# Passes over the experts' rows: first products two pairs, second transposes four pairs behind the row transposes, five buffers for each

## The chip, the cores and the metric

The kernel runs on one core of a Trainium2 chip. Its time is the device time of one execution in microseconds (us). The engines of the core are TensorE (PE, its weight loads PEld), VectorE (DVE), ScalarE (ACT), GpSimd (POOL) and SyncE (SP, which only issues DMAs here). A busy share is the part of a stretch in which an engine executes.

## The reference, cut to what matters

Input is `x` of 32 x 256 tokens of 256 values. A gated cross-attention comes first, then a gated feed-forward step over a mixture of experts:

```
x = x + tanh(g_xattn) * xattn(layernorm(x), ctx)
xf = layernorm(x)                                  # 8192 tokens x 256
scores = softmax(xf @ Wg.T); wk, idx = top_k(scores, 2)          # 16 experts
h[t,e] = u * silu(g),   u, g = split(xf @ W1[e])   # 256 -> 2 x 128
z = sum over the two chosen e of cw[t,e] * (h[t,e] @ W2[e])      # 128 -> 256
ys = gated(xf @ Ws1) @ Ws2                         # shared expert
x = x + tanh(g_ffn) * (z + ys)
```

The change touches only how `z` is computed.

## The kernel before

`flamingo` (L1668) runs four stages: `prepare`, `attend`, `mix` and `passes`. `mix` writes, for each token, a row of 516 floats into a scratch tensor in DRAM, sorted by its expert of pass 1: the running result (256), the normalised input of the experts (256, from column `YROW`), and the targets and weights of both choices (from `META_AT`). Slots without a token are filled with blank rows.

`passes` (L1449) goes over the sorted rows twice, once for each of the two experts of a token. One pass is 80 tiles of 128 rows, taken as 40 pairs. All tiles' expert weights lie in SBUF (`w_flat`); the place of a tile's expert is read from a table into registers (`load_weights_at`, L1579). For a pair q:

- SP loads its two tiles of 128 rows into the row tile `row[q % 10]` (L1504), after the sends from that tile are done (`scattered`, L1497). There are ten row tiles (`U = 10`).
- PE transposes the expert input (L1547, `ps_ey`), called T here. ACT copies it out as the high part (L1619), DVE subtracts for the low part (L1644): fp32 is split in two parts, and each product is three matmuls (L75 to L77).
- PE makes the first products (`hidden`, L1555, `ps_h`), called H. ACT takes Silu of the gate half (L1624), DVE multiplies by the other half and the token's weight (L1651, `a`).
- PE transposes `a` (L1564, `ps_a`), called A, and ACT and DVE split it again (L1629, L1657). PE makes the second products (`down`, L1571, `ps_z`), called D.
- DVE adds to the row tile (L1662, semaphore `final`). POOL then sends the row tile by two indirect DMAs (L1525): in pass 1 the full rows into the scratch tensor sorted for pass 2, in pass 2 the 256 result columns to `out`.

Each engine has its own program in a fixed order. `rounds` (L1475) writes out ten steps, then a loop over ten steps for the rest of the pass, and a tail. In step s PE does T of pair s, H of pair s-1, A of pair s-2, D of pair s-3; ACT and DVE follow the same scheme. All tiles between engines have two buffers. Between the passes SP waits for every send of pass 1 (L1512). During pass 1 SP also writes blank rows into the tails of the second scratch tensor, four times four tiles, after loads 10, 16, 22 and 28 (L1509 to L1511). Ahead of each pass PE runs 4 or 18 spare matmuls (`busy`, L1589).

Of the kernel before, what the change touches and what calls it, by code (L numbers as in the profile page):

```python
# [21 lines left out]
ACT = mybir.ActivationFunctionType  # L22
AX = mybir.AxisListType
F32 = mybir.dt.float32
F32R = mybir.dt.float32r
# [3 lines left out]
P = 128  # L29
B, N, D = 32, 256, 256  # L30
# [3 lines left out]
E, HID = 16, 128  # L34
# [3 lines left out]
DC = D // P  # L38
# [1410 lines left out]
def passes(nc, c):  # L1449


    U = 10
    ROUNDS = PAIRS // U
    YROW, META_AT = D, 2 * D
    with ExitStack() as ctx:
        sb, ps, sem = allocator(nc, ctx)
        row = [sb(f"prow{i}", [P, 2, ROW]) for i in range(U)]
        yT = [[sb(f"eyT{i}_{s}", [P, DC, 2 * P], F32R) for s in ("hi", "lo")] for i in range(2)]
        silu = [sb(f"silu{i}", [P, 2, HID]) for i in range(2)]
        a = [sb(f"a{i}", [P, 2, HID]) for i in range(2)]  # L1460
        aT = [[sb(f"aT{i}_{s}", [P, 2, P], F32R) for s in ("hi", "lo")] for i in range(2)]
        ps_y = [ps(f"ps_ey{i}", [P, DC, 2 * P]) for i in range(2)]
        ps_h = [ps(f"ps_h{i}", [P, 2, 2 * HID]) for i in range(2)]
# [27 lines left out]
        with nc.Block() as block:  # L1491
# [46 lines left out]
            @block.tensor  # L1538
            def _(pe):


                def transpose_rows(q, u, j):
                    pe.wait_ge(row_in[u], 32 * (j + 1))
                    wait(pe, yT_lo, q - 1)
                    for i in range(2):
                        for k in range(DC):
                            last = nc.tensor.transpose(ps_y[u % 2][:, k, i * P:(i + 1) * P],  # L1547
                                                       row[u][:, i, YROW + k * P:YROW + (k + 1) * P], c.ident[:, :])
                    last.then_inc(yT_done, 1)

                def split(at, first):

                    return (c.w_flat[:, bass.ds(at + first, D)], c.w_flat[:, bass.ds(at + (WHALF + first), D)])

                def hidden(q, p, at):  # L1555
                    pe.wait_ge(yT_lo, q + 1)
                    wait(pe, a_done, 2 * (q - 1))
                    for i in range(2):
                        token = slice(i * P, (i + 1) * P)
                        last = products(nc, ps_h[p][:, i, :], [  # L1560
                            (yT[p][0][:, k, token], yT[p][1][:, k, token], *split(at[i], k * D)) for k in range(DC)])
                    last.then_inc(h_done, 1)

                def transpose_a(q, p):  # L1564
                    pe.wait_ge(a_done, 2 * q + 2)
                    wait(pe, aT_lo, q - 1)
                    for i in range(2):
                        last = nc.tensor.transpose(ps_a[p][:, i, :], a[p][:, i, :], c.ident[:, :])  # L1568
                    last.then_inc(aT_done, 1)

                def down(q, p, at):  # L1571
                    pe.wait_ge(aT_lo, q + 1)
                    wait(pe, final, q - 1)
                    for i in range(2):
                        last = products(nc, ps_z[p][:, i, :], [
                            (aT[p][0][:, i, :], aT[p][1][:, i, :], *split(at[i], DC * D))])
                    last.then_inc(z_done, 1)

                def load_weights_at(known, q, u):  # L1579


                    _, at = nc.values_load_multi_w_load_instructions(
                        c.weights_at[0:1, bass.ds(2 * q + 2, 4)], engines=[mybir.EngineType.PE], min_val=0,
                        max_val=(E - 1) * WROW, skip_runtime_bounds_check_because="the table is made of min(., E - 1)")
                    known[u], known[u + 1] = at[0:2], at[2:4]

                for first, idle in ((0, 4), (ROUNDS, 18)):
                    exists, known = inside(first), {}
                    busy(nc, c, ps_h[0][:, :, :].rearrange("p i h -> p (i h)"), c.stats2[:, :], idle)  # L1589

                    def step(s, u, j):
                        if u == 0:
                            known.clear()
                            if exists(s - 3):
                                load_weights_at(known, s - 3, -3)
                        if u % 2 == 0:
                            load_weights_at(known, s - 1, u - 1)
                        if exists(s):
                            transpose_rows(s, u, j)
                        if exists(s - 1):  # L1600
                            hidden(s - 1, (u - 1) % 2, known[u - 1])
                        if exists(s - 2):
                            transpose_a(s - 2, u % 2)
                        if exists(s - 3):
                            down(s - 3, (u - 3) % 2, known[u - 3])

                    rounds(pe, step, first, lag=3)

            @block.scalar
            def _(act):  # L1610
                for first in (0, ROUNDS):
                    exists = inside(first)

                    def step(s, u, j):
                        if exists(s):
                            p = u % 2
                            act.wait_ge(yT_done, s + 1)
                            wait(act, h_done, s - 1)
                            nc.scalar.activation(yT[p][0][:, :, :], ps_y[p][:, :, :], ACT.Copy).then_inc(yT_hi, 1)  # L1619
                        if exists(s - 1):  # L1620
                            q, p = s - 1, (u - 1) % 2
                            act.wait_ge(h_done, q + 1)
                            wait(act, a_done, 2 * (q - 1))
                            nc.scalar.activation(silu[p][:, :, :], ps_h[p][:, :, HID:], ACT.Silu).then_inc(silu_done, 1)  # L1624
                        if exists(s - 2):
                            q, p = s - 2, u % 2
                            act.wait_ge(aT_done, q + 1)
                            wait(act, z_done, q - 1)
                            nc.scalar.activation(aT[p][0][:, :, :], ps_a[p][:, 0:2, :], ACT.Copy).then_inc(aT_hi, 1)  # L1629

                    rounds(act, step, first, lag=2)

            @block.vector
            def _(v):
                V = nc.vector
                for first, choice in ((0, 1), (ROUNDS, 0)):
                    exists = inside(first)
                    weight = META_AT + 2 + choice

                    def step(s, u, j):  # L1640
                        if exists(s):
                            p = u % 2
                            v.wait_ge(yT_hi, s + 1)
                            V.tensor_tensor(yT[p][1][:, :, :], ps_y[p][:, :, :], f32(yT[p][0][:, :, :]),  # L1644
                                            ALU.subtract).then_inc(yT_lo, 1)
                        if exists(s - 1):
                            q, p, b = s - 1, (u - 1) % 2, (u - 1) % U
                            v.wait_ge(silu_done, q + 1)
                            wait(v, aT_done, q - 1)
                            for i in range(2):  # L1650
                                V.scalar_tensor_tensor(a[p][:, i, :], ps_h[p][:, i, 0:HID],  # L1651
                                                       row[b][:, i, weight:weight + 1], silu[p][:, i, :],
                                                       ALU.mult, ALU.mult).then_inc(a_done, 1)
                        if exists(s - 2):
                            q, p = s - 2, u % 2
                            v.wait_ge(aT_hi, q + 1)
                            V.tensor_tensor(aT[p][1][:, :, :], ps_a[p][:, 0:2, :], f32(aT[p][0][:, :, :]),  # L1657
                                            ALU.subtract).then_inc(aT_lo, 1)
                        if exists(s - 3):
                            q, p, b = s - 3, (u - 3) % 2, (u - 3) % U  # L1660
# [4 lines left out]
                    rounds(v, step, first, lag=3)  # L1665


def flamingo(nc, x, xT, ctxT, g_xattn, g_ffn, WqT, Wk, Wv, Wout, bout, WgT, W1, W2, Ws1, Ws2, out, upto=9):  # L1668
# [81 lines left out]
```

## Time and profile before

| what | value |
|---|---|
| median of 3 runs | 997.89 us (995.73 to 1000.91) |
| profiled execution, time | 994.14 us |
| its span | 992.2 us |
| PE busy over the span | 919.1 us, 93% |
| DVE, ACT, POOL busy | 81%, 53%, 51% |
| pass 1, first transposes of rows | 724.21 us |
| pass 2, first transposes of rows | 862.17 us |
| last send to `out` begins | 984.25 us |

Times in the rows are counted from the span's start. PE busy is no measure of efficiency, but a stretch in which it is below 10 us in 10 has gaps in which it waited. The two passes take the last 270 of the 992 us. The runs spread over 0.5%.

### The profile page before, as it was taken

What the parts mean: (1) busy time and instruction counts of PE and PEld (TensorE: products, weight loads), DVE (VectorE), ACT (ScalarE), POOL (GpSimd) and SP (SyncE); (2) the same over time, 40 slices, a digit from 0 to 9 for tenths busy, and PEclk for the clock granted to TensorE, in tenths of its full rate; (3) what the DMA queues carried; (4) which work ended last, traced back from release to release, by engine and by line L of the source; (5) the groups of instructions that cost most, each with busy time, mean ns of one, the idle gap of its engine ahead of it and who ended that gap; (6) DMA issues with size and microseconds to landing.
All of it is one profiled execution on the core that took longest, in us unless ns stands there. A gap on an engine that the chain in (4) does not pass through costs nothing. (4 is left out here: it accounts for less than half of the span.)

```text
span 992.2 us, 21142 instructions
## 1 busy us (share of the span) xinstructions
PE 919.1 (93%) x6678; PEld 852.4 (86%) x6679; DVE 799.7 (81%) x1817; ACT 524.8 (53%) x1191; POOL 505.7 (51%) x627
## 2 busy tenths in 40 slices
PE   3799999999999999999879999998988899899994
PEld 2699999999999999998758888887778899699993
DVE  5799999999999999988658888888656767278773
ACT  6477777777777776554254445444133434144441
POOL 6645355354535445444433555555425657457765
PEclk9599999999999999999978999999899999999997
DMA  7313223322332232211161444442879999478880
GB/s 209 102 47 98 67 79 105 92 79 73 104 93 72 80 92 71 68 41 55 54 197 64 176 174 164 160 168 107 287 259 365 345 350 349 149 249 270 274 273 25
DMA packets 108327, 150.94 MB, mean 152 GB/s; under 512 B 21830, under 2 KB 72394, under 8 KB 108240
## 3 DMA queue, kind: packets, MB, share of 16 engines
q1 hardware_dynamic: 92880, 107.60, 35.5%
q0 software_dynamic: 15360, 42.24, 11.2%
q8 instruction: 48, 0.79, 0.3%
q14 instruction: 39, 0.32, 0.1%
HBM read 90.19 MB, written 65.90 MB: 157 GB/s over the span
## 5 line engine op out<-in xcount | busy, mean ns | idle before, releaser
L668 POOL TENSOR_TENSOR prob<-prob,row_sum 128x616 f32<-128x616 f32 x64 | 77.9, 1217 | 134.4 <-DVE row_sum L893 134.4
L1525 POOL DMA_INDIRECT rows_scratch<-prow x80 | 78.7, 984 | 60.3 <-DVE prow L1662 33.2
L1112 POOL DMA_INDIRECT rows_scratch<-row,slot x64 | 68.2, 1065 | 75.5 <-DVE row L1363 60.8
L1525 POOL DMA_INDIRECT out<-prow x80 | 78.7, 984 | 49.8 <-issue 26.4
L1619 ACT ACTIVATE eyT_hi<-ps_ey 128x512 fp32r<-128x512 f32 x80 | 47.9, 599 | 95.3 <-PE ps_ey L1547 95.3
L75 PE MATMUL ps_h<-w_flat,eyT_hi 128*128 x320 | 97.2, 304 | 0.0
L76 PE MATMUL ps_h<-w_flat,eyT_hi 128*128 x320 | 90.3, 282 | 0.0
L77 PE MATMUL ps_h<-w_flat,eyT_lo 128*128 x320 | 90.3, 282 | 0.0
L1644 DVE TENSOR_TENSOR eyT_lo<-ps_ey,eyT_hi 128x512 fp32r<-128x512 f32 x80 | 55.3, 691 | 41.2 <-ACT eyT_hi L1619 40.6
L75 PE MATMUL ps_s<-M_hi,xT_hi 128*128 128x308 f32 x256 | 82.0, 320 | 4.8 <-PEq L387 4.1
L1651 DVE SCALAR_TENSOR_TENSOR a<-ps_h,prow,silu 128x128 f32<-128x128 f32 x160 | 48.8, 347 | 46.5 <-ACT silu L1624 46.5
L806 ACT ACTIVATE prob<-prob,rstd 128x616 f32<-128x616 f32 x64 | 51.9, 811 | 64.6 <-DVE prob L883 64.6
L261 POOL TENSOR_TENSOR xT_lo<-xT_raw,xT_hi 128x512 fp32r<-128x512 f32 x32 | 41.2, 1286 | 87.8 <-ACT ctxb_hi L227 86.8
L232 DVE TENSOR_TENSOR PT_lo<-ps_pt,PT_hi 77x512 fp32r<-77x512 f32 x128 | 80.2, 666 | 0.0
L75 PE MATMUL ps_o<-PT_hi,V_hi 96*128 96x256 f32 x256 | 76.3, 298 | 3.4 <-DVE PT_lo L232 3.3
L76 PE MATMUL ps_s<-M_lo,xT_hi 128*128 128x308 f32 x256 | 79.1, 309 | 0.0
L77 PE MATMUL ps_s<-M_hi,xT_lo 128*128 128x308 f32 x256 | 79.0, 308 | 0.0
L75 PE MATMUL ps_o<-wo_hi,OT_hi 128*128 128x256 f32 x256 | 75.1, 293 | 1.4 <-DVE OT_lo L232 1.4
L77 PE MATMUL ps_o<-PT_hi,V_lo 96*128 96x256 f32 x256 | 73.1, 286 | 0.0
L76 PE MATMUL ps_o<-PT_lo,V_hi 96*128 96x256 f32 x256 | 73.0, 285 | 0.0
L76 PE MATMUL ps_o<-wo_lo,OT_hi 128*128 128x256 f32 x256 | 72.4, 283 | 0.0
L77 PE MATMUL ps_o<-wo_hi,OT_lo 128*128 128x256 f32 x256 | 71.8, 281 | 0.0
(268 smaller groups left out, 3369.4 us busy)
## 6 DMA issues: line engine op xcount, KB each, us to landing
prow<-rows_scratch SPq DMA_DIRECT2D x160, 258.0 KB, 3.9
rows_scratch<-blank SPq DMA_DIRECT2D x34, 258.0 KB, 4.1
xT_raw<-in_xT SPq DMA_DIRECT2D x32, 256.0 KB, 4.4
x_tok<-in_x SPq DMA_DIRECT2D x32, 256.0 KB, 3.0
x_scratch<-x_tok SPq DMA_DIRECT2D x32, 256.0 KB, 3.3
row<-x_scratch SPq DMA_DIRECT2D x16, 512.0 KB, 3.9
x_ahead<-in_x SPq DMA_DIRECT2D x26, 256.0 KB, 4.4
w_raw<-in_W SPq DMA_DIRECT2D x16, 256.0 KB, 3.5
```

What stands on the lines that cost most here:

```text
L75: nc.tensor.matmul(out, lh, rh, start=start and n == 0, stop=False)
L76: nc.tensor.matmul(out, lh, rl, start=False, stop=False)
L77: last = nc.tensor.matmul(out, ll, rh, start=False, stop=stop and n == len(pairs) - 1)
L232: nc.vector.tensor_tensor(lo, source, f32(hi), ALU.subtract).then_inc(done, 1)
L261: nc.gpsimd.tensor_tensor(a.xT[par][1][:, :, :], a.xT_raw[par][:, :, :], f32(a.xT[par][0][:, :, :]), ALU.subtract).then_inc(a.x_split, 1)
L668: nc.gpsimd.tensor_tensor(pr, pr, row_sum[i][:, :].unsqueeze(2).broadcast_to((P, H, CK)), ALU.mult).then_inc(normed, 1)
L806: nc.scalar.activation(prob[i][:, :], prob[i][:, :], ACT.Exp, scale=c.rstd1[:, bass.ds(2 * b + i, 1)]).then_inc(exp_done, 1)
L1112: pool.indirect_dma_start(c.rows1, bass.IndirectOffsetOnAxis(slot1[:, t:t + 1], 0), row[G % NX][:, i, :], None).then_inc(scattered[G % NX] ...
L1525: pool.indirect_dma_start(dram, bass.IndirectOffsetOnAxis(target, 0), row[u][:, i, 0:columns], None, bounds_check=bound, oob_is_err=False) ...
L1619: nc.scalar.activation(yT[p][0][:, :, :], ps_y[p][:, :, :], ACT.Copy).then_inc(yT_hi, 1)
L1644: V.tensor_tensor(yT[p][1][:, :, :], ps_y[p][:, :, :], f32(yT[p][0][:, :, :]), ALU.subtract).then_inc(yT_lo, 1)
L1651: V.scalar_tensor_tensor(a[p][:, i, :], ps_h[p][:, i, 0:HID], row[b][:, i, weight:weight + 1], silu[p][:, i, :], ALU.mult, ALU.mult).then_ ...
```

## The change

```diff
     U = 10
+    HIDDEN, TURN, DOWN = 2, 4, 5
+    NB = 5
...
-        yT = [[sb(f"eyT{i}_{s}", [P, DC, 2 * P], F32R) for s in ("hi", "lo")] for i in range(2)]
-        silu = [sb(f"silu{i}", [P, 2, HID]) for i in range(2)]
-        a = [sb(f"a{i}", [P, 2, HID]) for i in range(2)]
+        yT = [[sb(f"eyT{i}_{s}", [P, DC, 2 * P], F32R) for s in ("hi", "lo")] for i in range(NB)]
+        a = [sb(f"a{i}", [P, 2, HID]) for i in range(NB)]
...
-                            if exists(s - 3):
-                                load_weights_at(known, s - 3, -3)
-                        if u % 2 == 0:
-                            load_weights_at(known, s - 1, u - 1)
+                            if exists(s - DOWN):
+                                load_weights_at(known, s - DOWN - 1, -DOWN - 1)
+                                load_weights_at(known, s - TURN, -TURN)
+                        if u % 2 == 0 and exists(s - HIDDEN):
+                            load_weights_at(known, s - HIDDEN, u - HIDDEN)
                         if exists(s):
                             transpose_rows(s, u, j)
-                        if exists(s - 1):
-                            hidden(s - 1, (u - 1) % 2, known[u - 1])
-                        if exists(s - 2):
-                            transpose_a(s - 2, u % 2)
-                        if exists(s - 3):
-                            down(s - 3, (u - 3) % 2, known[u - 3])
+                        if exists(s - HIDDEN):
+                            hidden(s - HIDDEN, u - HIDDEN, known[u - HIDDEN])
+                        if exists(s - TURN):
+                            transpose_a(s - TURN, u - TURN)
+                        if exists(s - DOWN):
+                            down(s - DOWN, (u - DOWN) % 2, known[u - DOWN])
...
-                            wait(act, h_done, s - 1)
+                            wait(act, h_done, s - NB + 1)
...
-                            wait(act, a_done, 2 * (q - 1))
-                            nc.scalar.activation(silu[p][:, :, :], ps_h[p][:, :, HID:], ACT.Silu).then_inc(silu_done, 1)
+                            wait(act, aT_done, q - NB + 1)
+                            nc.scalar.activation(a[n][:, :, :], ps_h[p][:, :, HID:], ACT.Silu).then_inc(silu_done, 1)
...
-                            wait(v, aT_done, q - 1)
                             for i in range(2):
-                                V.scalar_tensor_tensor(a[p][:, i, :], ps_h[p][:, i, 0:HID],
-                                                       row[b][:, i, weight:weight + 1], silu[p][:, i, :],
+                                V.scalar_tensor_tensor(a[n][:, i, :], ps_h[p][:, i, 0:HID],
+                                                       row[b][:, i, weight:weight + 1], a[n][:, i, :],
                                                        ALU.mult, ALU.mult).then_inc(a_done, 1)
```

In step s PE now does T of pair s, H of pair s-2, A of pair s-4 and D of pair s-5. ACT and DVE take over the same distances (Silu and `a` at 2, the split of `aT` at 4, the add into the row tile at 5). `yT` and `a` have five buffers each, indexed `u % 5`; Silu writes into `a`, the `silu` tiles are gone, and DVE multiplies in place. `aT` and the PSUM tiles keep two. The waits for a free buffer look five pairs back. The tails of the loops are five steps for PE and DVE and four for ACT. The ten row tiles, the loads, the blank writes, the sends and their waits stay as they are.

## Rows read from the trace of the kernel before

**Rows 1.** Windows of 10 us: span, busy us (instructions) by engine; PE clock, DMA share, GB/s
```profile
750.00:760.00 10.00, 7.44 (x50) 7.07 (x49) 4.62 (x12) 2.58 (x6) 5.29 (x6) 0.83 1.02 341
...
830.00:840.00 10.00, 10.00 (x89) 9.87 (x88) 7.75 (x19) 4.71 (x12) 7.07 (x8) 1.00 0.99 364
...
900.00:910.00 10.00, 10.00 (x90) 10.00 (x89) 7.99 (x19) 4.92 (x12) 7.34 (x8) 1.00 0.91 272
```

**Rows 2.** Timeline of one step in pass 2: start, us, engine, line, operation
```profile
900.58 0.60 PE L1547 MATMUL ps_ey<-ident,prow 128*128 128x128 f32 x4
...
900.93 0.37 PE L75 MATMUL ps_h<-w_flat,eyT_hi 128*128 x1
...
901.13 0.28 PE L76 MATMUL ps_h<-w_flat,eyT_hi 128*128 x1
...
901.84 0.69 DVE L1644 TENSOR_TENSOR eyT_lo<-ps_ey,eyT_hi 128x512 fp32r<-128x512 f32 x1
...
903.09 0.61 DVE L1651 SCALAR_TENSOR_TENSOR a<-ps_h,prow,silu 128x128 f32<-128x128 f32 x2 [0.56 <-ACT silu L1624]
...
903.32 0.60 PE L1547 MATMUL ps_ey<-ident,prow 128*128 128x128 f32 x4
...
903.95 0.68 DVE L1662 TENSOR_TENSOR prow<-ps_z,prow 128x512 f32<-128x512 f32 x1
```

**Rows 3.** Timeline of POOL: sends of row tiles, two for each pair
```profile
737.00 0.99 POOL L1525 DMA_INDIRECT rows_scratch<-prow  x1 [0.30 <-issue]
...
904.06 0.98 POOL L1525 DMA_INDIRECT out<-prow  x1 [0.30 <-issue]
905.52 0.98 POOL L1525 DMA_INDIRECT out<-prow  x1 [0.48 <-issue]
906.81 0.98 POOL L1525 DMA_INDIRECT out<-prow  x1 [0.31 <-issue]
...
984.25 0.98 POOL L1525 DMA_INDIRECT out<-prow  x1 [0.30 <-issue]
```

**Rows 4.** Timeline of SP: the two loads of a row tile, for pairs 10, 60, 61
```profile
742.20 0.85 SPq L1504 DMA_DIRECT2D prow<-rows_scratch  x2
...
908.50 0.85 SPq L1504 DMA_DIRECT2D prow<-rows_scratch  x2
...
912.21 0.85 SPq L1504 DMA_DIRECT2D prow<-rows_scratch  x2
```

**Rows 5.** Landing of row loads, 900 to 914 and 738 to 830
```profile
DMA to landing us min/median/max: 3.3/3.6/3.9
...
DMA to landing us min/median/max: 3.2/4.7/8.0
```

**Rows 6.** Chain of waits in pass 1: start, us, what
```profile
743.09 0.92 SPq L1443
...
747.31 1.83 SPq L1501
...
855.79 2.10 DMA rows_scratch<-prow
```

**Rows 7.** Timeline of PE: row transposes of pairs 0, 2, 5, 11, 39, 40, 79
```profile
724.21 0.66 PE L1547 MATMUL ps_ey<-ident,prow 128*128 128x128 f32 x4 [1.07 <-DMA prow<-rows_scratch]
...
728.69 0.66 PE L1547 MATMUL ps_ey<-ident,prow 128*128 128x128 f32 x4 [0.27 <-DMA prow<-rows_scratch]
...
736.32 0.60 PE L1547 MATMUL ps_ey<-ident,prow 128*128 128x128 f32 x4
...
755.69 0.78 PE L1547 MATMUL ps_ey<-ident,prow 128*128 128x128 f32 x4 [1.96 <-DMA prow<-rows_scratch]
...
841.83 0.60 PE L1547 MATMUL ps_ey<-ident,prow 128*128 128x128 f32 x4
...
862.17 0.66 PE L1547 MATMUL ps_ey<-ident,prow 128*128 128x128 f32 x4 [0.71 <-DMA prow<-rows_scratch]
...
970.30 0.60 PE L1547 MATMUL ps_ey<-ident,prow 128*128 128x128 f32 x4
```

More of the change, by code:

```diff
@@ L1553, in split, with hidden @@
                     return (c.w_flat[:, bass.ds(at + first, D)], c.w_flat[:, bass.ds(at + (WHALF + first), D)])
-                def hidden(q, p, at):
+                def hidden(q, u, at):
+                    p, n = u % 2, u % NB
                     pe.wait_ge(yT_lo, q + 1)
@@ L1560, in hidden, with transpose_a @@
                         last = products(nc, ps_h[p][:, i, :], [
-                            (yT[p][0][:, k, token], yT[p][1][:, k, token], *split(at[i], k * D)) for k in range(DC)])
+                            (yT[n][0][:, k, token], yT[n][1][:, k, token], *split(at[i], k * D)) for k in range(DC)])
                     last.then_inc(h_done, 1)
-                def transpose_a(q, p):
+                def transpose_a(q, u):
+                    p, n = u % 2, u % NB
                     pe.wait_ge(a_done, 2 * q + 2)
@@ L1567, in transpose_a @@
                     for i in range(2):
-                        last = nc.tensor.transpose(ps_a[p][:, i, :], a[p][:, i, :], c.ident[:, :])
+                        last = nc.tensor.transpose(ps_a[p][:, i, :], a[n][:, i, :], c.ident[:, :])
                     last.then_inc(aT_done, 1)
@@ L1593, in step @@
                             known.clear()
-                            if exists(s - 3):
-                                load_weights_at(known, s - 3, -3)
-                        if u % 2 == 0:
-                            load_weights_at(known, s - 1, u - 1)
+                            if exists(s - DOWN):
[3 more added lines that the diff above has]
+                            load_weights_at(known, s - HIDDEN, u - HIDDEN)
                         if exists(s):
                             transpose_rows(s, u, j)
-                        if exists(s - 1):
-                            hidden(s - 1, (u - 1) % 2, known[u - 1])
-                        if exists(s - 2):
-                            transpose_a(s - 2, u % 2)
-                        if exists(s - 3):
-                            down(s - 3, (u - 3) % 2, known[u - 3])
-                    rounds(pe, step, first, lag=3)
+                        if exists(s - HIDDEN):
[4 more added lines that the diff above has]
+                            down(s - DOWN, (u - DOWN) % 2, known[u - DOWN])
+                    rounds(pe, step, first, lag=DOWN)
             @block.scalar
@@ L1615, in step @@
                         if exists(s):
-                            p = u % 2
+                            p, n = u % 2, u % NB
                             act.wait_ge(yT_done, s + 1)
-                            wait(act, h_done, s - 1)
-                            nc.scalar.activation(yT[p][0][:, :, :], ps_y[p][:, :, :], ACT.Copy).then_inc(yT_hi, 1)
-                        if exists(s - 1):
-                            q, p = s - 1, (u - 1) % 2
+                            wait(act, h_done, s - NB + 1)
+                            nc.scalar.activation(yT[n][0][:, :, :], ps_y[p][:, :, :], ACT.Copy).then_inc(yT_hi, 1)
+                        if exists(s - HIDDEN):
+                            q, p, n = s - HIDDEN, (u - HIDDEN) % 2, (u - HIDDEN) % NB
                             act.wait_ge(h_done, q + 1)
-                            wait(act, a_done, 2 * (q - 1))
-                            nc.scalar.activation(silu[p][:, :, :], ps_h[p][:, :, HID:], ACT.Silu).then_inc(silu_done, 1)
-                        if exists(s - 2):
-                            q, p = s - 2, u % 2
+                            wait(act, aT_done, q - NB + 1)
+                            nc.scalar.activation(a[n][:, :, :], ps_h[p][:, :, HID:], ACT.Silu).then_inc(silu_done, 1)
+                        if exists(s - TURN):
+                            q, p = s - TURN, (u - TURN) % 2
                             act.wait_ge(aT_done, q + 1)
@@ L1629, in step @@
                             nc.scalar.activation(aT[p][0][:, :, :], ps_a[p][:, 0:2, :], ACT.Copy).then_inc(aT_hi, 1)
-                    rounds(act, step, first, lag=2)
+                    rounds(act, step, first, lag=TURN)
             @block.vector
@@ L1641, in step @@
                         if exists(s):
-                            p = u % 2
+                            p, n = u % 2, u % NB
                             v.wait_ge(yT_hi, s + 1)
-                            V.tensor_tensor(yT[p][1][:, :, :], ps_y[p][:, :, :], f32(yT[p][0][:, :, :]),
+                            V.tensor_tensor(yT[n][1][:, :, :], ps_y[p][:, :, :], f32(yT[n][0][:, :, :]),
                                             ALU.subtract).then_inc(yT_lo, 1)
-                        if exists(s - 1):
-                            q, p, b = s - 1, (u - 1) % 2, (u - 1) % U
+                        if exists(s - HIDDEN):
+                            q, p, n, b = s - HIDDEN, (u - HIDDEN) % 2, (u - HIDDEN) % NB, (u - HIDDEN) % U
                             v.wait_ge(silu_done, q + 1)
-                            wait(v, aT_done, q - 1)
                             for i in range(2):
-                                V.scalar_tensor_tensor(a[p][:, i, :], ps_h[p][:, i, 0:HID],
-                                                       row[b][:, i, weight:weight + 1], silu[p][:, i, :],
+                                V.scalar_tensor_tensor(a[n][:, i, :], ps_h[p][:, i, 0:HID],
+                                                       row[b][:, i, weight:weight + 1], a[n][:, i, :],
                                                        ALU.mult, ALU.mult).then_inc(a_done, 1)
-                        if exists(s - 2):
-                            q, p = s - 2, u % 2
+                        if exists(s - TURN):
+                            q, p = s - TURN, (u - TURN) % 2
                             v.wait_ge(aT_hi, q + 1)
@@ L1658, in step @@
                                             ALU.subtract).then_inc(aT_lo, 1)
-                        if exists(s - 3):
-                            q, p, b = s - 3, (u - 3) % 2, (u - 3) % U
+                        if exists(s - DOWN):
+                            q, p, b = s - DOWN, (u - DOWN) % 2, (u - DOWN) % U
                             v.wait_ge(z_done, q + 1)
@@ L1663, in step @@
                                             ALU.add).then_inc(final, 1)
-                    rounds(v, step, first, lag=3)
+                    rounds(v, step, first, lag=DOWN)
 def flamingo(nc, x, xT, ctxT, g_xattn, g_ffn, WqT, Wk, Wv, Wout, bout, WgT, W1, W2, Ws1, Ws2, out, upto=9):
```

## The prediction

> **What bounds the kernel now.** I read the busy shares by stretch first, because the change touches only the last 270 us. There TensorE (PE) is close to full, at full clock, in nearly every 10 us; the DMA engines stand at 0.99 to 1.02 in the first pass and at 0.91 in the second [rows 1]. So two limits lie close together, and the question is which waits end last.
>
> The timeline of one undisturbed step says what PE's order is worth [rows 2]. Row transposes begin at 900.58 and again at 903.32: 2.74 us for each pair. PE queues transposes, first products H, second transposes A, second products D without a gap. What a longer distance between them could hide is already hidden: the low part for H is done at 901.84 + 0.69 = 902.53, while H that uses it follows the transposes at 903.32; `a` is done at 903.09 + 0.61 = 903.70, and A comes after this H, over 1 us later. So I give the looser order nothing in the steady state.
>
> The other thing in rows 2 is the end of a pair's life: the add that frees its row tile to be sent begins 0.63 us after the next step has begun and ends at 903.95 + 0.68 = 904.63, which is 4.05 us after the start (900.58) of the step in which its D ran. Now I follow the row tile round its ring of ten [rows 3, 4]. Sends start at 905.52 (0.89 after the add) and 906.81 (1.29 later). The load into the same tile is issued at 912.21, 5.40 us after the second send; for the pair before it is 904.06 to 908.50, 4.44 us. Nothing else holds SP there, so this is the landing of the send. The tile's second load goes out 0.52 us after the first and lands in 3.6 us (median; 3.3 to 3.9) [rows 5].
>
> **The change part by part.** H runs two steps after the row transposes instead of one, A four instead of two, D five instead of three. Instructions, transfers and bytes stay the same: per pair 4 + 12 + 2 + 6 on PE, 3 activations, 5 VectorE operations, 2 sends, 2 loads.
>
> *Five buffers for `yT` and `a`, Silu into `a`, looser waits.* The same activation writes another tile. PE waited on nothing of these in the steady step, so 0 gained; nothing is added to ACT or DVE. `ps_ey`, `ps_h`, `ps_a`, `ps_z` keep two banks, and their waits are for work that ends earlier than before relative to use.
>
> *Register loads for weights.* One more at the top of each loop body and tail, eight in all. The nearest row is SP's load of four registers for the blank writes, 0.92 us (743.09) [rows 6], so 0 to 7 us; I take 0, because PE will be waiting for rows anyway (below). Without this cover it is +7, though a part would still lie beside queued products.
>
> *The row tile is held two steps longer, and there are still ten.* This is the term that counts. Call c the time from the start of the step with D of a pair to the moment when its successor in the tile can be transposed. Pass 2: 4.05 + 0.89 + 1.29 + 4.9 (mean of 4.44 and 5.40) + 0.52 + 3.6 + 0.1 = 15.4; ends 14.6 (4.44, 3.3) and 16.5 (5.40 and a slower load of 4.2); I take 15.5. Before, the pair ten ahead of the load ran D seven steps before it was needed: 7 x 2.74 = 19.2 us, so c fitted with some 4 us over. Now it has five steps: 13.7 us. It doesn't fit, and each turn of five pairs lasts c instead of 13.7: +1.8.
>
> Pass 1, the same sum: the wait for the first send is 5.20 us with hardly a load beside it (737.00 to 742.20) [rows 3, 4]; over the stream loads land in 4.7 us (3.2 to 8.0) [rows 5]. The light end is 4.05 + 0.89 + 1.29 + 5.2 + 0.52 + 3.5 + 0.1 = 15.6. The full end is what the old order just allowed: from 830 to 840 PE was busy 10.00 of 10 us with the DMA engines at 0.99 [rows 1], so c was at most 7 x 2.74 = 19.2. A slower ring puts less on the DMA engines, so I stand nearer the light end: 16.6.
>
> *Blank tails.* Four times in pass 1 SP does blank writes from 743.09 until it can turn to the next load at 747.31, 4.2 us [rows 6]. Before, only part of that reached PE: the transposes at 755.69 had idled 1.96 us for a row [rows 7]. A ring without slack passes on what SP's own idle time (pair period about 3.3, two register loads and issues about 1.5) does not absorb. Between 0 and 4 x 4.2 = 17; I take 4 x 1.5 = 6.
>
> *Fill.* Before, transposes 0 to 5 of pass 1 take 724.21 to 736.32, 12.1 us, with H, A and D already among them [rows 7]. After, H 0 waits behind transposes 2 (4.5 us in, when the row lands), but steps 3 and 4 hold no D and hardly an A: 4.5 + 1.9 (transposes and H 0) + 1.9 + 2.1 = 10.4. Pass 2 likewise 10.5. So transposes 9 begin at 724.21 + 10.4 + 4 x 2.74 = 745.6 and in pass 2 at 862.17 + 10.5 + 11.0 = 883.6.
>
> *Middle.* From pair 9 to pair 39 there are six turns. Pass 2: 883.6 + 6 x 15.5 = 976.6 against 970.30 [rows 7]: +6.3. Pass 1: 745.6 + 6 x 16.6 + 6 = 851.2 against 841.83: +9.4.
>
> *Drain.* GpSimd needs 2 x 1.29 = 2.58 us a pair. After the last transposes the add of pair 35 (of forty) comes 2.74 + 2.4 (a step without transposes) + 1.3 = 6.4 us later, the four others faster than GpSimd can send them, so the last send starts 6.4 + 0.9 + 9 x 1.29 = 18.9 us after the last transposes. Before, it was 984.25 - 970.30 = 13.95 and 855.79 - 841.83 = 13.96 [rows 3, 6, 7]. So +5.0 a pass, twice. The wait for all sends between the passes stays.
>
> Sum: 6.3 + 9.4 + 5.0 + 5.0 = +25.7 us. The profiled execution took 994.14 us (span 992.2), so 1019.8 there. It lies 3.8 us below the median of the runs (997.89), to which the forecast refers: 997.9 + 25.7 = 1023.6, say 1023. The other ends: c of 14.6 and 15.6 without the blanks' 6 us gives +0.9 - 2.6 + 10.0 = +8.3, 1006. With 16.5, 19.2 and the full 17 us it would be +12.3 + 36.0 + 10.0 = +58, which I don't believe whole: at that pace (3.8 us a pair) the DMA engines would idle over a quarter of pass 1, and the latencies would then be the light ones. I let the range end at +43, about three quarters of it.
>
> **Rivals.**
>
> *The slack suffices (PE stays the bound).* The last send of pass 1 lands in 2.10 us when nothing else moves [rows 6]. Were sends that fast once fewer tiles are in flight, c would be 4.05 + 0.89 + 1.29 + 2.1 + 0.65 + 0.52 + 3.3 + 0.1 = 12.9 < 13.7. Then pass 2's last transposes come 3.0 us earlier by the fill, pass 1's 1.7, and the drain takes 10.0: +5, 1003. Against it: the send at 737.00 took 5.20 with hardly a load beside it. The Trainium skill, DMA: Bandwidth & Descriptors, section Latency and other measured facts, says that a lighter load on HBM makes a DMA's fixed cost smaller, which would lead here; the 5.20 us does not agree, the 2.10 us does.
>
> *Faster: PE's seams close.* The first product after transposes takes 0.20 us to the next (900.93 to 901.13), where the following take 0.12 [rows 2]; so again at D: 0.16 us a step, 13 us over 80. If those were waits on semaphores that the longer distance clears, and rows kept up as in the rival above, the result is 1003 - 13 = 990. It decides only if c is under 13.7. Against it: those semaphores had been up for over 1 us.
>
> *The clock falls too.* With the wait of 1.96 us in it the stretch 750 to 760 had a granted clock of 0.83 [rows 1, 7], as if 3.4 of the 10 us had gone at 1.2 GHz: 1.7 us lost. If each of the twelve turns had one wait that long, +20: 1043. Against it: the waits should be spread, 0.4 us a step.
>
> That the change doesn't lengthen the hold can't be: the add waits for D, and D is issued in the fifth step.
>
> **Numbers.** Ring without slack 0.78 (1008 to 1040); slack suffices 0.11 (1003); seams 0.04 (990); clock 0.07 (1043 and more). Range 1005 to 1041. A change of under 0.5% (5 us) can't be told from none: faster 0.05, same 0.06, slower 0.89.
>
> **What would show it.** PE should idle before row transposes with a row load as releaser, in pass 2 nearly everywhere after its tenth pair, 8 us or more in sum; the distance between transposes should average 3.1 us there and 3.3 in pass 1; PE's busy time should fall from 10.0 to about 9 in 10 us. SP's waits should be for sends throughout. GpSimd's last send should start 19 us after the last transposes. Waits of 4.9 and 5.2 us for sends should stand nearly unchanged: if they shrink to 3, I am wrong by the first rival; if H or A waits for ACT or DVE, my first step is wrong.

## The result and the profile after

The changed kernel takes 1056.97 us (median of 10 runs, 1052.34 to 1062.34), the kernel before 995.32 us (10 runs, 990.37 to 1000.91). The ratio is 1.062, with an interval of 1.0586 to 1.0654: +61.6 us. "Slower" was forecast, the size was not: the forecast was 1023, and the range ended at 1041.

The profiled execution has a span of 1052.3 us against 992.2. Where the 60.1 us went, by the starts of PE's row transposes (T) and of POOL's sends:

| stage, us | before | after | difference | forecast |
|---|---|---|---|---|
| pass 1, T 0 to T 39 | 117.6 | 144.4 | +26.8 | +9.4 |
| pass 1, T 39 to last send | 14.0 | 22.6 | +8.6 | +5.0 |
| to T 0 of pass 2 | 6.4 | 6.3 | -0.1 | 0 |
| pass 2, T 40 to T 79 | 108.1 | 126.8 | +18.7 | +6.3 |
| pass 2, T 79 to last send | 13.9 | 21.1 | +7.2 | +5.0 |

Ahead of the passes 1.1 us are gained, which no part of the change explains. In the thirteen profiles of this case pass 1 begins between 719.5 and 724.4 us, so this is scatter.

All four stages with the pipeline in them are longer, and each by more than forecast. What PE waited for tells of two different things. The waits of PE over both passes in the changed kernel (who waited, for what: us in total, times, longest):

```profile
PE ps_ey L1548 <- issue: 26.4, 10, 6.3
PE ps_ey L1548 <- DMA prow<-rows_scratch: 23.4, 21, 2.5
PE ps_h L75 <- issue: 4.3, 2, 2.2
PE ps_z L75 <- DVE aT_lo L1660: 1.4, 4, 0.4
```

And in the kernel before:

```profile
PE ps_ey L1547 <- DMA prow<-rows_scratch: 10.6, 9, 2.4
PE ps_ey L1547 <- issue: 2.6, 4, 1.4
```

The waits for row loads grew from 10.6 to 23.4 us, as the prediction said they would. The largest item is another: "issue", time in which nothing that the profile shows held PE back. It grew from 2.6 to 26.4 us in only ten places. The timeline of PE shows one of them, at the second loop top of pass 2 (pair 60), and what follows it:

```profile
955.88 0.28 PE L77 MATMUL ps_z<-w_flat,aT_lo 128*128 x1
...
959.55 1.11 PE L1548 MATMUL ps_ey<-ident,prow 128*128 128x128 f32 x4 [3.39 <-issue]
...
960.67 0.41 PE L76 MATMUL ps_h<-w_flat,eyT_hi 128*128 x1
...
963.85 0.60 PE L1548 MATMUL ps_ey<-ident,prow 128*128 128x128 f32 x4
```

PE idles 3.39 us. Then the same transposes take 1.11 instead of 0.60 us and a product 0.41 instead of 0.28 us. The windows of this stretch (span, busy us by engine, granted clock of PE, DMA share, GB/s) give the reason:

```profile
950.00:960.00 10.00, 6.15 (x50) 5.96 (x51) 5.29 (x12) 2.52 (x6) 6.51 (x7) 0.97 0.86 261
960.00:970.00 10.00, 10.00 (x78) 10.00 (x77) 6.09 (x15) 3.82 (x10) 3.33 (x4) 0.86 0.56 180
```

From 950 to 960 PE was busy for 6.15 of 10 us. From 960 it was busy throughout, but at a mean granted clock of 0.86, so part of it at the lower of the two levels (1.2 GHz): 78 instructions instead of the 90 of [rows 1]. A stop is paid twice, by the idle time and by the slow stretch behind it.

What does PE's queue do in those 3.39 us? It loads registers. The instructions of the line in `load_weights_at` (duration in ns, least, median and most), in the changed kernel and then in the kernel before:

```profile
L1585 PEldq TENSOR_LOAD <-weights_at x56: 995/1058/3007, 725.1 to 1026.9; - x56
```

```profile
L1582 PEldq TENSOR_LOAD <-weights_at x50: 327/340/1017, 720.4 to 972.2; - x50
```

The same instruction takes 1.06 us where it took 0.34. Three of them stand at the top of the loop body, ahead of the transposes; there they begin at 955.59, 956.78 and 958.24 and take 999, 1176 and 1058 ns. The transposes begin at 959.55, when the last has ended. In the six loop bodies these steps are 6.4, 3.9, 4.2, 2.7, 3.6 and 3.9 us longer than 2.74 us, and the step behind each 1.3 to 2.4 us more: some 35 us of excess around them, of which the slow ring of row tiles would have taken a part anyway. Loads in other places of pass 1 stopped PE too: one of 3.01 us, begun at 774.65, is followed by an idle time of 2.3 us.

### The profile page after: what moved, and what is told of

Read it like the earlier page. It is cut to its first block and busy times, and to the rows that moved or that the text cites. A ratio compares the mean times of both kernels' runs of the same rounds, so it can differ in the third digit from the quotient of the medians.

```text
span 1052.3 us, 21052 instructions
## 1 busy us (share of the span) xinstructions
PE 933.6 (89%) x6678; PEld 862.4 (82%) x6679; DVE 801.3 (76%) x1817; ACT 525.0 (50%) x1191; POOL 505.2 (48%) x627
## 3 DMA queue, kind: packets, MB, share of 16 engines
q0 software_dynamic: 15360, 42.24, 10.6%
## 5 line engine op out<-in xcount | busy, mean ns | idle before, releaser
L75 PE MATMUL ps_h<-w_flat,eyT_hi 128*128 x320 | 101.7, 318 | 4.3 <-issue 4.3
L1112 POOL DMA_INDIRECT rows_scratch<-row,slot x64 | 67.7, 1058 | 75.4 <-DVE row L1363 60.8
L1548 PE MATMUL ps_ey<-ident,prow 128*128 128x128 f32 x320 | 54.9, 299 | 50.2 <-issue 26.4
L76 PE MATMUL ps_h<-w_flat,eyT_hi 128*128 x320 | 94.3, 295 | 0.0
L77 PE MATMUL ps_h<-w_flat,eyT_lo 128*128 x320 | 93.9, 293 | 0.0
L1654 DVE SCALAR_TENSOR_TENSOR a<-ps_h,prow,a 128x128 f32<-128x128 f32 x160 | 48.8, 347 | 56.0 <-ACT a L1628 56.0
L1548 PEld LDWEIGHTS ps_ey<-ident,prow 128*128 128x128 f32 x320 | 38.5, 151 | 58.5 <-issue 47.2
```

What stands on the lines that cost most here:

```text
L75: nc.tensor.matmul(out, lh, rh, start=start and n == 0, stop=False)
L76: nc.tensor.matmul(out, lh, rl, start=False, stop=False)
L77: last = nc.tensor.matmul(out, ll, rh, start=False, stop=stop and n == len(pairs) - 1)
L1112: pool.indirect_dma_start(c.rows1, bass.IndirectOffsetOnAxis(slot1[:, t:t + 1], 0), row[G % NX][:, i, :], None).then_inc(scattered[G % NX] ...
L1654: V.scalar_tensor_tensor(a[n][:, i, :], ps_h[p][:, i, 0:HID], row[b][:, i, weight:weight + 1], a[n][:, i, :], ALU.mult, ALU.mult).then_inc ...
```

## Experiments

### The address of a register load

The old distances (1 and 3) make `load_weights_at` read its four table entries from entry 2q + 2 with q odd, which is a multiple of four entries, 16 bytes. The new ones (2, 4 and 6) are all even: every load starts 8 bytes behind a multiple of 16 (counted from the start of the table's tile). In e1 the changed kernel's table stands two entries further up; in e2 the old kernel's does, so that its loads take the odd place.

```diff
-    V.tensor_copy(c.weights_at[:, 2:2 + CHOICES * SLOT_TILES], ps_table[...])
+    V.tensor_copy(c.weights_at[:, 4:4 + CHOICES * SLOT_TILES], ps_table[...])
...
-    c.weights_at[0:1, bass.ds(2 * q + 2, 4)]
+    c.weights_at[0:1, bass.ds(2 * q + 4, 4)]
```

> The changed kernel with the expert table moved by two elements, so that TensorE's loads of four registers start at a multiple of 16 bytes again, as in the kernel before. Theory A (the slow register loads are the larger part of the loss): each load falls from 1.0 us at least to 0.33, the idle time of PE at the six loop tops from 3.4 us or more to about 1, the clock stays up there, and the time falls from 1057 to 1015 to 1028. Theory B (the ring of row tiles alone makes the loss, and PE would have waited for rows where it now waits for registers): the time stays above 1045. Theory C (the address does not matter, it is another property of the loads): they stay at 1.0 us and the time at 1057.

Measured: 1033.28 us, ratio to before 1.0393 (1.0365 to 1.0421). That lies between the two ranges that were expected, 1015 to 1028 and above 1045, nearer to the first: theory A is right for the loads, but they are not the larger part of the loss. The loads are back at 0.33 us, and "issue" has left the list of PE's large waits:

```profile
L1585 PEldq TENSOR_LOAD <-weights_at x56: 328/336/901, 725.8 to 1012.5; - x56
...
PE ps_ey L1548 <- DMA prow<-rows_scratch: 42.9, 24, 5.7
PE ps_ey L1548 <- issue: 1.9, 3, 0.9
```

So the address alone costs 1.062 - 1.0393 = 0.0227, 22.6 us, give or take 4 by the two intervals. A part of the gain goes back at once: waits for rows rise from 23.4 to 42.9 us. Two delays on one engine don't add: while PE stood at its register loads, rows arrived.

> The kernel before with the table moved by two elements, so that its four-register loads start 8 bytes past a multiple of 16, as in the changed kernel. Theory A: the smallest load rises from 0.33 to 1.0 us; the two at each loop top cost 1.4 us more there, the others stay beside queued products, and with some clock loss in pass 1 the time rises by 8 to 20 us, to 1003 to 1015. Theory C: loads and time stay as before (995).

Measured: 1015.64 us, 1.0216 (1.0187 to 1.0246). The kernel before with only its table shifted is 21.4 us slower (2.16% of 992.63), just above the 8 to 20 us that were expected: both passes and both drains are longer.

```profile
L1582 PEldq TENSOR_LOAD <-weights_at x50: 997/1197/3498, 720.5 to 997.5; - x50
```

e13 shifts the table of the kernel before by one entry, 4 bytes, to see whether only the step of 8 bytes is dear.

> The kernel before with the table moved by one element instead of two: four-register loads start 12 or 4 bytes past a multiple of 16. If any start off a multiple of 16 is slow, the smallest load takes 1.0 us as in e2 and the time is near e2's 1015. If 8 bytes past was special, it stays at 0.33.

Measured, in a single execution: 1015.97 us, beside 992.26.

```profile
L1582 PEldq TENSOR_LOAD <-weights_at x50: 997/1187/2417, 718.2 to 993.9; - x50
```

The same duration and the same loss. A load of four registers took 0.33 us from a multiple of 16 bytes and 1.0 us or more from the two other kinds of start that were met, 4 and 8 bytes behind one. Why is not settled by these runs. SP's loads of two registers (`rows_at`, L1501) start at multiples of 8 bytes, and show no such difference: their shortest take 0.47 us whether the start is a multiple of 16 or 8 bytes behind one.

### The ring of ten row tiles

e3 takes the kernel before, with its old distances, and gives it eight row tiles instead of ten. The time from D of a pair to the load's deadline is then five steps, as in the changed kernel, but the pipeline is as short as before.

```diff
-    U = 10
+    U = 8
```

> The kernel before (distances 1, 2, 3) with eight row tiles and loops of eight pairs: a successor has five steps after D instead of seven, as in the changed kernel, but the pipeline is as short as before and the register loads are aligned. Ring theory (five steps of 13.7 us do not hold a turn of 15 to 17): rows are late in both passes, +15 to +30 us, 1010 to 1025, of which two more loop tops take 1 us. Rival (the latencies shrink with fewer tiles in flight): within 5 us of 995.

Measured: 1025.67 us, 1.0329 (1.0292 to 1.0367), 0.7 above the range that was expected. With `U` the loops have eight steps instead of ten (52 register loads on PE instead of 50), and the blank writes begin two loads earlier; the order is that of before.

```profile
PE ps_ey L1547 <- DMA prow<-rows_scratch: 32.0, 20, 5.5
```

| stage, us | before | e3 (eight tiles) | e1 (new order, short loads) | forecast |
|---|---|---|---|---|
| T 0 to T 39 | 117.6 | 142.4 | 140.9 | 127.0 |
| drain of pass 1 | 14.0 | 14.5 | 20.2 | 18.9 |
| T 40 to T 79 | 108.1 | 115.2 | 118.4 | 114.4 |
| drain of pass 2 | 13.9 | 14.2 | 19.4 | 18.9 |

e1's profiled execution was its slowest, 5.8 us above its median. Both middles of e3 are about those of e1; the drains are not. (In pass 1 they are made up differently: T 9 begins 28.2 us after T 0 in e3, where a ring of eight has already come round, and 22.9 in e1.) That divides the change: the middle grows by the five steps of time that the ring is left with, the drain by the depth of the pipeline.

Could what is left in e1 be the register loads themselves, now short but still ahead of T at the loop top? e4 moves them behind the transposes, just ahead of their first use.

```diff
     if exists(s):
         transpose_rows(s, u, j)
+    if u % 2 == 0 and exists(s - HIDDEN):
+        load_weights_at(known, s - HIDDEN, u - HIDDEN)
...
+    if u < 2:
+        load_weights_at(known, s - DOWN - 1 + u, -DOWN - 1 + 2 * u)
     down(s - DOWN, (u - DOWN) % 2, known[u - DOWN])
```

> As e1 (aligned table), and the three loads at a loop top are spread: each stands just ahead of the products that need it, behind the row transposes and other work already queued. Theory A: the rest of the idle time at the loop tops goes, 0.5 to 1 us each, 3 to 8 us under e1. Ring theory: PE waits for the rows there instead, within 3 us of e1.

Measured: 1034.26 us, 1.0418 (1.039 to 1.0445): no faster than e1. T 0 to T 39 takes 141.1 us and T 40 to T 79 115.5. PE waits for rows instead. Once short, the loads cost nothing that can be measured, because the ring sets the pace.

### The blank writes

From its first to its last T pass 2 of e4 fits the forecast within 1.1 us, that of e1 within 4; pass 1 is 14 us too long in both. Its long waits stand at pairs 11, 17, 23 and 29, each a few pairs behind a burst of blank writes. The second of them, in PE's timeline of e1, with the window around it, and then the chain of waits that leads to it (start, us, what):

```profile
780.00:790.00 10.00, 6.78 (x46) 6.79 (x47) 2.95 (x7) 2.30 (x6) 1.72 (x3) 0.68 0.96 324
...
783.22 1.11 PE L1548 MATMUL ps_ey<-ident,prow 128*128 128x128 f32 x4 [5.67 <-DMA prow<-rows_scratch]
...
787.53 0.60 PE L1548 MATMUL ps_ey<-ident,prow 128*128 128x128 f32 x4
...
771.08 0.30 SPq L1443
771.55 0.35 SPq L1446
...
773.35 0.64 SPq L1446
774.04 1.47 SPq L1502
...
776.21 6.89 DMA prow<-rows_scratch
```

SP issues blank writes (L1446) until 773.99, and only then turns to the row load. That load lands 6.89 us later, at 783.10, when PE has stood for 5.67 us; then the step takes 4.31 us (783.22 to 787.53) where 2.74 is usual, in a window with a mean clock of 0.68. The kernel before has such a stop behind the first burst, at pair 11 (755.69) [rows 7]: 1.96 us.

Two things can be meant: SP's time, or the traffic of the writes. e5 takes e1 and writes the blanks of one expert after each of the loads 10 to 25, so that SP is never away for long, while the bytes stay. e6 does the same in the kernel before.

```diff
-    (four experts' blanks after loads 10, 16, 22, 28)
+    if 0 <= q - U < E:
+        blank_tail(sp, q - U)
```

> As e1 (distances 2, 4, 5, table aligned), and SP's blank writes of pass 1 no longer go in four bursts of four after loads 10, 16, 22, 28, but one by one after loads 10 to 25. In e1 PE stood still for 4.5 to 5.9 us at pairs 11, 17, 23 and 29 and then ran 4 us at the lower clock. Blank theory (a ring without slack passes each burst of SP on to PE, and the clock falls on top): these four stops go, pass 1 shortens by 12 to 20 us, the time falls from e1's 1033 to 1013 to 1021. Ring theory alone (the stops only take up waits that the ring makes anyway): within 5 us of e1.

Measured: 1029.41 us, 1.0356 (1.0327 to 1.0385), 3.7 us better than e1 (0.37% of 994.07), with intervals that overlap. The expectation failed: pass 1 still takes 135.3 us from T 0 to T 39. After the fill its six turns of five pairs take 21.8, 19.6, 19.1, 17.7, 17.1 and 16.8 us. The first ones, beside the writes, are long; the last ones are near the forecast of 16.6. The stops are gone and small waits stand in their place:

```profile
PE ps_ey L1554 <- DMA prow<-rows_scratch: 32.8, 28, 2.4
```

> The kernel before with the blank writes one by one, as in e5. There the ring has two steps more, and the waits of its pass 1 come to 9.7 us in all. If the bursts make them, 3 to 9 us faster (984 to 990). If they come from the DMA engines being full in pass 1, whose bytes are the same, within 3 us of 993.

Measured: 991.29 us, 0.9964 (0.9947 to 0.9981): -3.6 us. So SP's long absences are worth some 3.6 us in the kernel before, and about as much in the new order, as far as the noise lets one see. What the blank writes cost beyond that can be their traffic, or SP's time for them, which e5 and e6 spread but did not remove. e11 (from e1) and e12 (from the kernel before) write all sixteen blanks after the last load of pass 1, when only sends are left to do.

```diff
-                        (blank writes inside the loop of loads)
+                    blank_tails(nc, sp, nc.sync, c, c.rows0, 0, range(E), c.blanked0)
```

> As e1 (distances 2, 4, 5, table aligned), and all sixteen blank writes go out after the last load of pass 1, while PE and GpSimd finish the pass. They then neither hold SP nor share the DMA engines with the ring. If blanks (4 MB) are what keeps turns of pass 1 at 17 to 22 us in e5 instead of the 16.6 that I had reckoned, the turns fall to 16 to 17.5, pass 1 from 135 to 118 to 124 us, and the time to 1012 to 1020. If the row traffic of full rows alone makes them, the turns stay at 18 to 20 and the time within 6 us of e5's 1029.

Measured: 1019.63 us, 1.0277 (1.0245 to 1.0309), 11.5 us better than e1 (1.16%), at the upper end of what was expected. T 0 to T 39 takes 124.2 instead of 140.9 us. Its turns of five pairs take 17.5, 16.8, 16.7, 17.0, 16.8 and 16.7 us. The drain pays some back: 22.5 instead of 20.2 us. The traces of e5 and e11 speak for the traffic as the larger part: in pass 1 the mean time from a pair's second send to the reload of its tile is 6.5 us in e5 and 5.3 in e11, in pass 2 4.3 in both. Where SP waited for the send, the send itself took 5.5 us of this in e5 (22 of 30 reloads) and 4.4 in e11 (29 of 30). No run removes the traffic and keeps SP's time. One turn of the ring in e11, from the step with D of a pair (T at 779.54) to the T of the pair whose rows take its tile:

```profile
779.54 0.65 PE L1546 MATMUL ps_ey<-ident,prow 128*128 128x128 f32 x4
...
782.93 0.68 DVE L1663 TENSOR_TENSOR prow<-ps_z,prow 128x512 f32<-128x512 f32 x1
...
784.49 0.98 POOL L1524 DMA_INDIRECT rows_scratch<-prow  x1 [0.81 <-issue]
785.77 0.99 POOL L1524 DMA_INDIRECT rows_scratch<-prow  x1 [0.30 <-issue]
...
790.85 0.85 SPq L1505 DMA_DIRECT2D prow<-rows_scratch  x2
...
796.27 0.65 PE L1546 MATMUL ps_ey<-ident,prow 128*128 128x128 f32 x4 [0.96 <-DMA prow<-rows_scratch]
```

796.27 - 779.54 = 16.73 us. Of it 5.08 us pass from the second send to the load's issue, where I had put 5.2, and 5.42 from the load to the transposes, where I had put 4.1. I had added one microsecond to the turn without a place for it; it belongs there. The 5.08 us are not all the landing of the send: SP sees the send at 790.19, 4.42 us after its start, and then loads the two registers with the addresses (0.48 us) before it issues the load.

> The kernel before with all blank writes after the last load of pass 1, as in e11. If its 9.7 us of waits in pass 1 come from the blank writes' traffic and time on SP together, they go and the time is 983 to 988, unless the drain of pass 1, in which SP must now write blanks for 12 us, grows by as much. If they come from row traffic alone, within 3 us of 993.

Measured: 983.76 us, 0.9912 (0.9887 to 0.9937), the fastest of all, better than both kernels. T 0 to T 39 takes 108.9 us instead of 117.6. PE's waits for rows fall from 10.6 to 5.3 us, and a window in the first third of pass 1, where [rows 1] has 7.44 busy us and a clock of 0.83, is full:

```profile
750.00:760.00 10.00, 10.00 (x90) 10.00 (x89) 7.67 (x18) 4.52 (x12) 7.10 (x8) 1.00 1.02 371
...
PE ps_ey L1545 <- DMA prow<-rows_scratch: 5.3, 5, 1.6
```

e12 and e11 differ in the new order alone, with short register loads and no blanks beside the loads: 1.0277 - 0.9912 = 3.65%, 36 us. In their profiles that is +15.2 (T 0 to T 39), +7.9 (drain, with the blank writes in it), +8.7 (T 40 to T 79) and +5.1 (drain).

### Half the distance

e9 is e5 with distances of 2, 3 and 4: the row tile is held one step longer than before instead of two. At each loop top one register load is enough for A and D instead of two.

```diff
-    HIDDEN, TURN, DOWN = 2, 4, 5
+    HIDDEN, TURN, DOWN = 2, 3, 4
```

> As e5, with distances 2, 3, 4: the row tile is held one step longer than in the kernel before instead of two. The successor has six steps (16.5 us) against a turn of about 15.5 in pass 2 and 16.6 in pass 1. Ring theory: nearly all waits for rows in pass 2 go (its length falls from 115 to 118 to 108 to 111 us), the drains shorten by 2.5 us each, 12 to 18 us under e5. Rival (the number of pairs between stages costs PE in another way): under 6 us below e5.

Measured: 1003.68 us, 1.0097 (1.007 to 1.0125), 25.7 us under e5, where 12 to 18 were expected.

```profile
PE ps_ey L1554 <- DMA prow<-rows_scratch: 17.7, 12, 2.5
```

T 40 to T 79 takes 107.4 us, 1.5 more than in e6 (105.9): six steps of 2.74, 16.4 us, hold pass 2's turn of 15.5. Its six turns of five pairs, T 49 to T 79, take 83.1 us in both kernels; the 1.5 us lie in the fill, which differs by as much between the kernel before (24.5) and e6 (22.8). Pass 1's turn, with the blank writes beside it, doesn't fit: 126.0 us against 118.4. The drains take 17.1 and 16.5 against 14.0 and 13.9, some 3 us for one step where two cost 5. Against e6 the first step costs 12.4 us in all and the second (e5) 25.7 more: the loss grows once the turn no longer fits.

e10 is e6 with the register loads at the loop top moved behind the transposes, to see whether they cost the old kernel anything.

> As e6, and at the loop tops the register loads stand behind the row transposes instead of ahead of them. The kernel before loses 0.2 to 0.5 us at each of six loop tops. If that is the loads, 1 to 3 us under e6; if it is the branch, the same as e6.

Measured: 992.21 us, 0.998 (0.9963 to 0.9997), within the interval of e6. With loads of 0.33 us there is nothing to gain there.

Not tried: the new order with enough row tiles to keep the old slack. Doubled to twenty they don't fit into SBUF beside the rest.

## Why the prediction was wrong

**Register loads for weights: failed, the largest miss.** The prediction took 0 for them, at most 7 us. They cost 22.6 us (after against e1), and 21.4 in the old kernel (e2). The step counted eight added loads (the traces show six, 56 against 50) by a row of another engine's load (0.92 us, SP) and never asked whether the fifty that were there would keep their duration. Their row stood in the trace of before (0.34 us in the median) and was not read. What changed was the address: q at a load went from odd to even. The cover named, that PE will be waiting for rows anyway, held only once the loads were short (e4 gains nothing on e1). Three loads of some 1.0 to 1.2 us in a row ahead of T emptied PE's queue.

**Blank tails: failed, the cost mis-sized.** Taken at 6 us. By e1 and e11 the blanks cost 16.7 us between T 0 and T 39 in the new order (11.5 in the whole kernel, as in e11 they lengthen the drain). That is the upper bound of 17 us, but for another reason than the bound's: spreading SP's absence (e5) brought only 3.7 us over the whole kernel. The rest is, by the longer times from send to reload in e5, mostly the traffic, beside sends and loads whose latency is part of the turn. With bursts the clock comes on top, as in the stop of e1 shown above. How these parts divide is argued, not shown.

**Ring of ten row tiles: right in mechanism, near in size.** In pass 2, T 40 to T 79 was to take 114.4 us and took 115.5 (e4), 115.1 (e5) and 114.8 (e11); the kernel as changed took 126.8, with the register loads in it. That this fits within 1.1 us is partly luck: the fill was 1.5 to 1.9 us longer than forecast, and the six turns took 91.9 to 92.2 us instead of 6 x 15.5 = 93.0. One reading in the turn was loose: the 4.44 and 5.40 us were called the landing of the send alone, while SP's own load of two registers (0.55 us in the mean in pass 2) lies in them. The sum is the same. Pass 1's turn was to last 16.6 and lasted 16.7 to 17.0 in e11 behind the first. e3 shows that the time between D and the reload is the cause of the longer middles: fewer tiles with the old order lose about the same.

**Looser order: 0, right.** PE's waits for DVE in the new order are 1.4 us in all, those for ACT don't appear. In e9, where the ring keeps up, the turns of pass 2 take 83.1 us as in e6 with the old order.

**Fill: near.** T 9 began 22.9 us after T 0 in pass 1 and 23.2 after T 40 in pass 2, forecast 21.4; in e1 it is 22.9 and 22.7. Before it was 23.1 and 24.5, so 0.2 and 1.3 us were gained in the changed kernel where 1.7 and 3.1 were forecast.

**Drain: right, and a little short.** Forecast 18.9 us. With short register loads and no blanks in it, 19.1 in both passes (e4), 19.7 and 19.1 (e5), 20.2 and 19.4 (e1). The changed kernel's 22.6 and 21.1 carry the long loads of the tails.

**The rivals.** "The slack suffices" fell: in the changed kernel the mean time from the second send to the load is 6.1 us in pass 1 and 4.1 in pass 2, against 7.7 and 4.8 before. The waits did shrink while the DMA share fell (from 1.00 between 740 and 840 to 0.84 between 740 and 860, and in pass 2 from 0.84 to 0.68); the Trainium skill, DMA: Bandwidth & Descriptors, section Latency and other measured facts, says that a lighter load on HBM makes a DMA's fixed cost smaller, and the trace agrees in direction. They stayed far above the 2.1 us that this rival needed. "The seams close" fell: nothing became faster. "The clock falls too" came near in size, but not as the rival had it. It happened behind a few long stops and not behind every turn. A stop at the first loop top of pass 1 in the changed kernel, and the window in which it ends:

```profile
755.22 1.11 PE L1548 MATMUL ps_ey<-ident,prow 128*128 128x128 f32 x4 [6.27 <-issue]
...
750.00:760.00 10.00, 4.78 (x31) 4.79 (x32) 1.65 (x6) 1.33 (x4) 2.49 (x3) 0.66 0.95 300
```

The same window stands in [rows 1] with 7.44 busy us, 50 instructions and a clock of 0.83. What the clock cost over both passes can be read from windows from the first T to the last send of each pass, in the kernel before and then in the changed one:

```profile
724.21:855.79 131.58, 122.19 (x979) 117.13 (x980) 88.58 (x200) 50.67 (x120) 77.72 (x79) 0.97 0.91 318
862.17:984.25 122.08, 113.29 (x960) 111.71 (x960) 88.14 (x200) 50.43 (x120) 77.70 (x80) 0.97 0.75 238
```

```profile
723.11:890.04 166.93, 132.68 (x983) 125.09 (x984) 89.44 (x200) 50.79 (x120) 77.71 (x80) 0.92 0.75 250
896.38:1044.36 147.98, 122.06 (x960) 118.16 (x960) 89.41 (x200) 50.84 (x120) 77.69 (x79) 0.92 0.63 196
```

For the same work PE is busy 254.7 us instead of 235.5, 19.2 more, while the mean granted clock falls from 0.97 to 0.92. Full speed counts 1 and 1.2 GHz counts 0.5, so a mean of 0.92 over 314.9 us takes away 25 us of full speed, and 0.97 over 253.7 us takes away 8: an estimate of up to 17 us for the clock. So by this estimate up to a quarter or so of the 61.6 us is slow work and not waiting. The prediction's sum had no term for it; it is contained in the costs of the register loads, the blanks and the ring as the experiments measured them. In e1 PE is busy 247.3 us, so the long register loads account for some 7 of the 19.2 us.

**The sum, redone with measured terms.** Of the 61.6 us, 22.6 are the register loads. The other 39.0 stand against a forecast of 25.7. Pass 1 explains the 13 us between: its T 0 to T 39 was 13.9 us over the forecast in e1 (140.9 against 127.0), of which e11 gives 16.7 - 6 = 10.7 to the blanks, and the rest lies in a fill longer by 1.5 us and turns of 16.9 instead of 16.6 in the mean. The drains miss by 1.3 and 0.5 us in e1. T 40 to T 79 was 4.0 over in e1. Together this is 19.7 us, more than the 13 us, because e1's profiled execution was slow. In e4, whose profile is its fastest execution, the four stages miss by 14.1, 0.2, 1.1 and 0.2 us, 15.6 in all. Its time is 41.5 us above the kernel before, 15.8 more than the forecast of 25.7. These stage numbers are of single profiled executions, so a microsecond or two more or less in one of them is not explained.

## What to carry to other kernels

- When a pipeline is made deeper, follow every buffer whose life crosses it round its ring, with the latencies of the transfers in the turn. Here the first step more cost pass 2 nothing in its turns and the second some 9 us (83.1 and 92.2), and nothing waited for what the distance gave. The depth is paid again in each drain.
- A changed index changes addresses. Compare the duration of the same instruction before and after; a small one that stands in threes ahead of the busiest engine can empty its queue and then cost the clock as well.
- Put background transfers where the ring does not turn. In the kernel before the same blank writes cost 8.7 us beside the loads and less than 1 us in the drain; in the new order 16.7 and 2.3.

## What the runs showed of the hardware

- TensorE's load of four registers from SBUF took 0.34 us in the median and 1.0 at most from a start on a multiple of 16 bytes (50 loads in the kernel before, 56 in e1), and 1.0 us at least, 1.06 to 1.2 in the median and up to 3.5, from starts 4 or 8 bytes behind one (e13; the changed kernel and e2). The Trainium skill, DMA: Bandwidth & Descriptors, section Latency and other measured facts, puts the floor of a `tensor_load` at about 600 ns; the traces here do not agree, and the measurement decides: most aligned loads take half of it, and the shortest of the others 1.0 us.
- A row load issued right behind four blank writes landed late: 6.89 us in the stop shown above, against 3.6 in the median of an undisturbed pass 2 [rows 5]. With such loads inside a ring without slack, spreading the writes helped by 3.7 us and taking them out of the ring's time by 11.5.
